# Mixture of slots: the slot maxima reach all partitions through a DRAM row and GpSimd subtracts them, in place of products with a ones row

### What is the reference?

```python
xn = rms_norm(x, gamma_x)
se = rms_norm(slot_embeds, gamma_slot)
logits = jnp.einsum('bsd,etd->bset', xn, se)
dispatch = jax.nn.softmax(logits, axis=1)
slots = jnp.einsum('bsd,bset->betd', xn, dispatch)
h = jax.nn.gelu(slots @ w1, approximate=False)
processed = h @ w2
combine = jax.nn.softmax(logits.reshape(b, s, e * t), axis=-1)
out = jnp.einsum('bnd,bsn->bsd', processed.reshape(b, e * t, d), combine)
```

### What does the change do?

Each step, the four columns of slot maxima are written to a row of 512 numbers in DRAM, and that row is read back into all 128 partitions (`spread_slot_top`, on SyncE's queue). GpSimd subtracts it from the evicted `shifted` tile (`lower`), and ScalarE exponentiates the result, adding back the token's maximum as its bias. The products with the ones row, `top_rows`, `split_top` and `keep_top_row` are gone. TensorE's logits of tiles 2 and 3 wait for VectorE's eviction of the bank in place of the exponential. The slot products run over token tiles 0 to 2 of both halves before tile 3 of either. The diff, cut to its core:

```diff
-                run_steps(sp, step, FIRST_STEP, 3, 13, B + 1)
-                moe.sync(sp)
+                run_steps(sp, step, FIRST_STEP, 3, 13, B)
+                moe.sync(sp, lambda: step(B, B % 2))
...
-    ones = early.take([P], BF16, rows=2)
...
-    top_parts = L.sb("top_parts", [P, T, 2], BF16)
-    top_row = early.take([2, T, P], BF16, rows=2)
-    shifted = late.take([2, E_T])
+    slot_top = early.take([2, E_T])
+    slot_top_laid = nc.dram_tensor("moe_slot_top_laid", [2, E_T], F32).ap()
+    shifted, lowered = late.take([2, E_T]), late.take([2, E_T])
...
         def top_unit(f, fu, i):
             dve.wait_ge(top_mm, 8 * f + i + 1)
+            if i == 0:
+                upto(dve, slot_top_out, 16 * (f - 1))
+            if i == T:
+                upto(dve, weight_ok, 4 * (f - 1))
             nc.vector.reduce_max(top[:, fu, i:i + 1], ps[:, BK_TOP + i % 2, :], AXX).then_inc(top_ok, 1)
...
-        def split_top(f, fu):
-            dve.wait_ge(top_ok, 8 * f + 4)
-            upto(dve, row_mm, f)
-            nc.vector.tensor_scalar(top_parts[:, :, 0], top[:, fu, 0:T], -1.0, None,
-                                    ALU.mult).then_inc(parts_ok, 1)
-            dve.wait_ge(parts_ok, 2 * f + 1)
-            nc.vector.scalar_tensor_tensor(top_parts[:, :, 1], top[:, fu, 0:T], -1.0, top_parts[:, :, 0],
-                                           ALU.mult, ALU.subtract).then_inc(parts_ok, 1)
...
+                    upto(dve, lowered_ok, 4 * s + i - 1)
...
+                top_unit(f, fu, 2)
                 top_unit(f, fu, 3)
-                split_top(f, fu)
...
+        def lower(s, u, i):
+            pool.wait_ge(shifted_ok, 4 * s + i + 1)
+            if i == 0:
+                pool.wait_ge(slot_top_in, 16 * (s + 1))
+            upto(pool, weight_ok, 4 * s + i - 1)
+            nc.gpsimd.tensor_tensor(lowered[:, i % 2, :], shifted[:, i % 2, :], slot_top[:, u, :],
+                                    ALU.subtract).then_inc(lowered_ok, 1)
+
         def step(s, u, attention=None):
             h, g, f, p = s + 3, s + 2, s + 1, s - 1
+            if live(s):
+                lower(s, u, 0)
+                lower(s, u, 1)
+            if s in (0, 1):
+                attention(2 * s)
+            if live(s):
+                lower(s, u, 2)
+                lower(s, u, 3)
             if live(f):
                 take_token(f, 1 - u)
             if live(p):
                 take_rstd(core, pool, ln_y, p)
...
-        with sp.Fori(0, B) as b:
-            sp.wait_ge(x_ok, b + 1)
-            sp.dma_start(dram["out"][b].rearrange("(t p) d -> p t d", p=P),
-                         x[:, b, :, :]).then_inc(stored, 16)
+    def sync(sp, finish_heads):
+        def spread_slot_top(f):
+            sp.wait_ge(top_ok, 8 * f + T)
+            upto(sp, slot_top_in, 16 * (f - 1))
+            sp.dma_start(slot_top_laid[f % 2].rearrange("(t p) -> p t", p=P),
+                         top[:, f % 2, 0:T], allow_slow_non_contiguous=True).then_inc(slot_top_out, 16)
+            sp.wait_ge(slot_top_out, 16 * (f + 1))
+            upto(sp, lowered_ok, 4 * (f - 1))
+            sp.dma_start(slot_top[:, f % 2, :], slot_top_laid[f % 2].partition_broadcast(P)).then_inc(slot_top_in, 16)
+
+        spread_slot_top(0)
+        finish_heads()
+        for b in range(B):
+            if live(b + 1):
+                spread_slot_top(b + 1)
+            if live(b - 1):
+                store(sp, b - 1)
+        store(sp, B - 1)
         sp.wait_ge(stored, 16 * B)
+
+    def store(sp, b):
+        sp.wait_ge(x_ok, b + 1)
+        sp.dma_start(dram["out"][b].rearrange("(t p) d -> p t d", p=P), x[:, b, :, :]).then_inc(stored, 16)
...
-        def dispatch_weights(s, i):
-            act.wait_ge(rank_mm, 4 * s + i + 1)
+        def dispatch_weights(s, u, i):
+            act.wait_ge(lowered_ok, 4 * s + i + 1)
             if i == 0:
                 upto(act, slot_mm, 2 * s)
-            nc.scalar.activation(weight[:, i, :], ps[:, BK_LOGIT + i % 2, :], ACT.Exp).then_inc(weight_ok, 1)
+            nc.scalar.activation(weight[:, i, :], lowered[:, i % 2, :], ACT.Exp,
+                                 bias=top[:, u, T + i:T + i + 1]).then_inc(weight_ok, 1)
...
-        def keep_top_row(f, fu):
-            act.wait_ge(row_mm, f + 1)
-            upto(act, rank_mm, 4 * (f - 1))
-            nc.scalar.copy(top_row[:, fu, :, :], row_ps[0:2, 0:E_T].rearrange(
-                "r (i p) -> r i p", i=T)).then_inc(row_ok, 1)
...
-                    for k in ((0,), (1,), (2, 3), ())[i]:
-                        dispatch_weights(s, k)
+                    for k in ((), (0,), (1,), (2, 3))[i]:
+                        dispatch_weights(s, u, k)
                     act.wait_ge(turned_mm, 4 * s + i + 1)
...
         def logits(s, u, i):
 
             if i >= 2:
-                pe.wait_ge(weight_ok, 4 * s + i - 1)
+                pe.wait_ge(shifted_ok, 4 * s + i - 1)
             nc.tensor.matmul(ps[:, BK_LOGIT + i % 2, :], tokenT[:, u, i * P:i * P + P], slotT[:, :],
-                             start=True, stop=False, skip_group_check=True).then_inc(logit_mm, 1)
-
-        def subtract_top(s, u, i):
+                             start=True, stop=True).then_inc(logit_mm, 1)
+
+        def turn(s, i):
 
             pe.wait_ge(shifted_ok, 4 * s + i + 1)
-            nc.tensor.matmul(ps[:, BK_LOGIT + i % 2, :], ones[:, :], top_row[:, u, :, :], start=False,
-                             stop=True, skip_group_check=True).then_inc(rank_mm, 1)
-
-        def turn(s, i):
-
             upto(pe, combine_ok, 4 * s + i)
             for e in range(T):
                 last = nc.tensor.transpose(ps[:, BK_TURNED, e * P:e * P + P],
                                            shifted[:, i % 2, e * P:e * P + P], core.ident[:, :])
             last.then_inc(turned_mm, 1)
-
...
-        def top_rows(f):
-
-            pe.wait_ge(parts_ok, 2 * (f + 1))
-            for i in range(T):
-                last = nc.tensor.transpose(row_ps[0:2, i * P:i * P + P], top_parts[:, i, :],
-                                       core.ident_bf[:, :])
-            last.then_inc(row_mm, 1)
...
                 logits(s, u, 0)
-                pe.wait_ge(row_ok, s + 1)
                 for i in range(1, T):
                     logits(s, u, i)
-                    subtract_top(s, u, i - 1)
                     turn(s, i - 1)
                     if i == 1 and live(f):
...
-                subtract_top(s, u, 3)
...
-                for j in range(2):
-                    if j == 1:
-                        if live(f):
-                            top_rows(f)
-                        turn(s, 3)
-                    for t in range(T):
-                        if j == 0:
-                            pe.wait_ge(weight_ok, 4 * s + t + 1)
-                        for e in (2 * j, 2 * j + 1):
-                            last = nc.tensor.matmul(wide(e), weight[:, t, e * P:e * P + P], token[:, u, t, :],
-                                                    start=t == 0 and e == 2 * j, stop=t == T - 1,
-                                                    skip_group_check=True)
-                    last.then_inc(slot_mm, 1)
+                for tiles in (range(T - 1), range(T - 1, T)):
+                    for j in range(2):
+                        for t in tiles:
+                            if j == 0:
+                                pe.wait_ge(weight_ok, 4 * s + t + 1)
+                            for e in (2 * j, 2 * j + 1):
+                                last = nc.tensor.matmul(wide(e), weight[:, t, e * P:e * P + P], token[:, u, t, :],
+                                                        start=t == 0 and e == 2 * j, stop=t == T - 1,
+                                                        skip_group_check=True)
+                        if t == T - 1:
+                            last.then_inc(slot_mm, 1)
+                        elif j == 0:
+                            turn(s, 3)
...
```

More of the change, by code:

```diff
@@ L1462, in soft_mixture @@
                                                     L.sem("tokenT_bf_ok"))
[L1463 to L1466, removed]
+    top_mm, top_ok = L.sem("top_mm"), L.sem("top_ok")
+    slot_top_out, slot_top_in = L.sem("slot_top_out"), L.sem("slot_top_in")
+    logit_mm, shifted_ok, lowered_ok, weight_ok = (L.sem("logit_mm"), L.sem("shifted_ok"), L.sem("lowered_ok"),
+                                                   L.sem("weight_ok"))
     turned_mm, combine_ok = L.sem("turned_mm"), L.sem("combine_ok")
@@ L1475, in soft_mixture @@
     warm = L.sb("warm", [P, 1])
-    BK_LOGIT, BK_TOP, BK_ROW, BK_T, BK_TURNED, BK_WIDE = 0, 2, 3, 4, 5, 6
-    row_ps = ps[:, BK_ROW, :].bitcast(BF16)
+    BK_LOGIT, BK_TOP, BK_T, BK_TURNED, BK_WIDE = 0, 2, 4, 5, 6
     def wide(t):
@@ L1571, in step @@
                     top_unit(f, fu, 1)
-                    top_unit(f, fu, 2)
             if live(f):
+                top_unit(f, fu, 2)
                 top_unit(f, fu, 3)
```

(23 more changed lines are left out.)

### What does the profiler show before the change?

The page is one execution under the profiler, slowest core; times in us unless marked ns, Lnnn a source line. Parts: engine busy times, 40 slices in busy tenths (PEclk is TensorE's granted clock), DMA queues, the critical chain, the costliest instruction groups (busy, mean ns, idle before and its releaser), DMA issues.

```text
span 1353.4 us, 29381 instructions
## 1 busy us (share of the span) xinstructions
PE 1236.0 (91%) x10244; PEld 740.4 (55%) x10276; DVE 1101.1 (81%) x3037; ACT 822.6 (61%) x1524; POOL 661.0 (49%) x970
## 2 busy tenths in 40 slices
PE   6999899887889899999999999998999999999996
PEld 3666566665544444444444444443676676676674
DVE  6999998766888899999899999887777777777753
ACT  3444445565458888888788888885444444444443
POOL 4444454566545566666666766655332232232221
PEclk9999999998879999999899999999999999999999
DMA  6100000003225555555555555521000000000000
GB/s 194 33 1 1 1 1 1 3 9 110 67 66 151 154 152 155 164 161 153 153 159 160 161 159 160 152 68 42 9 17 9 9 17 8 9 17 8 9 17 16
DMA packets 79735, 99.23 MB, mean 73 GB/s; under 512 B 11685, under 2 KB 56165, under 8 KB 79589
## 3 DMA queue, kind: packets, MB, share of 16 engines
q1 hardware_dynamic: 79588, 97.36, 24.3%
HBM read 41.69 MB, written 46.66 MB: 65 GB/s over the span
## 4 chain that ended last, share of the span: by engine, by line
PE 67%; DVE 13%; issue 6%; DMA 4%; POOL 4%; ACT 4%; SPq 1%; POOLq 0%; DVEq 0%; ACTq 0%
PE ps L1330 8%; PE ps L1276 6%; PE ps L537 5%; PE ps L1885 4%; PE ps L1929 4%; PE ps L1919 4%; PE ps L1909 4%; PE ps L1818 4%; DVE att_stacks L266 3%; PE ps L1831 3%; PE ps L1290 3%; PE ps L514 2%; ACT att_e L1194 2%; PE ps L524 2%; PE ps L529 2%
## 5 line engine op out<-in xcount | busy, mean ns | idle before, releaser
L1194 ACT ACTIVATE att_e<-ps 128x512 f32<-128x512 f32 x640 | 349.5, 604 | 62.2 <-PE ps L1276 58.5
L1136 POOL TENSOR_SCALAR_AFFINE_SELECT att_e<-att_e 128x512 f32<-128x512 f32 (+1 forms) x320 | 174.1, 545 | 166.4 <-ACT att_e L1194 164.0
L1276 PE MATMUL ps<-att_stacks 50*128 50x384 bf16 (+3 forms) x1024 | 222.7, 310 | 33.6 <-ACT att_e L1194 20.5
L1290 PE MATMUL ps<-att_stacks 48*128 48x384 bf16 (+3 forms) x1024 | 217.7, 310 | 8.7 <-DVE att_top L1009 3.9
L1330 PE MATMUL ps<-att_e,att_v 128*32 128x256 f32 (+2 forms) x2560 | 212.6, 405 | 2.9 <-POOL att_e L1136 0.7
L1276 PEld LDWEIGHTS ps<-att_stacks 50*128 50x128 bf16 x1024 | 66.9, 95 | 215.5 <-issue 108.4
L1006 DVE TENSOR_REDUCE att_top<-ps 128x2 f32<-128x1024 f32 x128 | 155.4, 1218 | 30.0 <-PE ps L1310 27.4
L1008 DVE TENSOR_REDUCE att_top<-ps 128x2 f32<-128x768 f32 x128 | 121.6, 950 | 16.4 <-PE ps L1310 13.6
L1510 DVE TENSOR_REDUCE moe_top<-ps 128x1 f32<-128x512 f32 x128 | 84.4, 681 | 13.1 <-PE ps L1811 9.0
L1310 PEld LDWEIGHTS ps<-att_future_bf 64*128 64x128 bf16 x1280 | 75.6, 98 | 25.5 <-issue 2.8
L1310 PE MATMUL ps<-att_future_bf 64*128 64x128 bf16 (+1 forms) x1280 | 84.4, 209 | 0.0
(11 more groups left out here) (199 smaller groups left out, 2803.3 us busy)
## 6 DMA issues: line engine op xcount, KB each, us to landing
att_stacks<-att_laid_out SPq DMA_DIRECT2D x128, 192.0 KB
att_o_laid<-att_o_groupT SPq DMA_DIRECT2D x64, 256.0 KB, 3.1
att_laid_out<-att_prep SPq DMA_DIRECT2D x32, 384.0 KB, 3.0
att_prep<-att_prep SPq DMA_DIRECT2D x64, 128.0 KB, 2.4
att_laid_out<-att_prep SPq DMA_DIRECT2D x32, 256.0 KB, 3.1
x<-in_x SPq DMA_DIRECT2D x16, 256.0 KB, 3.1
att_laid_out<-att_prep SPq DMA_DIRECT2D x32, 128.0 KB, 2.8
att_o_heads<-att_o_laid SPq DMA_DIRECT2D x16, 256.0 KB, 3.5
```

Source lines behind the costliest of these rows:

```text
L1136: nc.gpsimd.affine_select(blocks, blocks, pattern, ALU.is_ge, 0.0, 0, -1).then_inc(causal_ok, 1)
L1194: nc.scalar.activation(e[:, j, i * N:i * N + N], ps[:, BK_SCORE + i, :], ACT.Exp, scale=DH ** -0.5).then_inc(exp_ok, 1)
L1276: last = nc.tensor.matmul(ps[:, BK_SCORE + i, c:c + N - tile * P], k_stack[rows, u, pair, tile * P:tile * P + P], q_stack[rows, u, pair, t ...
L1290: nc.tensor.matmul(top_bank(n, i)[:, c:c + (qt + 1) * P], q_stack[rows, u, head // 2, qt * P:qt * P + P], k_stack[rows, u, head // 2, 0:(q ...
```

### What were the times without the change?

| what | us |
| --- | --- |
| time, median of 3 runs (lowest to highest) | 1349.53 (1348.42 to 1351.01) |
| the profiled execution's own time | 1355.34 |
| span of the profile | 1353.4 |
| TensorE busy (PE) | 1236.0, 91% |
| VectorE busy (DVE) | 1101.1, 81% |
| ScalarE busy (ACT) | 822.6, 61% |
| GpSimd busy (POOL) | 661.0, 49% |

### What did the forecast say?

The prediction took TensorE to bound the mixture stage: 1.64 - 0.35 = 1.3 us gained a batch, over 16 batches 20 us, so 1349.5 - 20 = 1329 us, between 1321 and 1340.

### Did it help?

| what | before | after |
| --- | --- | --- |
| time, median of 20 runs each, us (lowest to highest) | 1350.25 (1346.33 to 1358.89) | 1346.84 (1341.66 to 1351.18) |
| span of the profiled execution (its own time) | 1353.4 (1355.34) | 1349.1 (1351.18) |
| GpSimd busy, us | 661.0 | 742.7 |
| TensorE busy, us | 1236.0 | 1210.0 |

The account below looks back on a forecast made before the run.

Parts of the forecast that it names:

- What bounds the stage, and what leaves the chain: Mixture stage: TensorE bounds each batch except about 1.2 us of VectorE work; ones-row products and maxima turn leave, about 1.6 us.
- The size of the gain per batch: Mixture batch of 25.4 us: 1.64 us leaves the chain, 0.35 is given back, so 1.3 us is gained.
- The piece given back: End of a batch: slot halves end about 0.5 us apart, so VectorE's second half waits about 0.35 us.
- GpSimd's path in a steady batch: Logit tile to weights: grows from about 1.7 to 2.6 us; last weights about 1 us early, tile 2's just in time.
- the way named to a slower kernel: GpSimd's subtractions beside VectorE's reductions take 2.3 us or so, batch 0.7 us longer, 1361 us; chance of slower 0.09.
- 16 batches: Whole mixture stage: the gain of 1.3 us a batch holds for 16 batches, 20 us in all.
- Two small DMAs, with most of a batch to land in: Added in each mixture batch: two small DMAs, with most of a batch to land in.

### Why was the prediction wrong: the first two steps are not like the other fourteen?

- **What bounds the stage, and what leaves the chain.** The forecast said that TensorE bounds a mixture batch and that four products with the ones row (1.33 us) and the turn of the maxima (0.31 us) leave its chain. Right: both are gone from it, and a steady batch fell from 25.40 to 23.75 us. But the chain no longer stays on TensorE: ahead of the slot products of tile 2 it runs over two of ScalarE's exponentials, 1.28 us, in which TensorE ran eight slot records and then waited 0.19 us.
- **The size of the gain per batch.** Forecast 1.3 us (1.64 less 0.35), measured 1.65. From the step's start to the last slot product the chain became 1.92 us shorter (12.66 to about 10.74), not 1.64. Other products next to the removed ones also take less time on the chain: the f32 turns 0.39 us less (three of a batch's four groups 0.44 us each, where each took 0.59 behind a product with the ones row), the bf16 products for the maxima 0.16 and the f32 logits 0.15. Against that, the slot products with the detour over ScalarE take 0.46 us more (3.78 to 4.24). The forecast had neither term. The piece given back, because the two slot halves now end close together, was 0.27 us (VectorE's work after the last slot product 0.84 to 1.11 us), against 0.35 forecast.
- **GpSimd's path in a steady batch.** The forecast had the last weights about 1 us early and those of tile 2 just in time. Right: the last exponential ended at 1112.08 us, about 1.3 us ahead of its first product (an estimate from its place among the 20 slot records that start at 1111.91), and TensorE waited 0.19 us for tile 2. GpSimd's 128x512 subtraction took 1.30 us, close to the 1.27 us taken for it; that it would take some 2.3 us beside VectorE, the way named to a slower kernel, did not happen. ScalarE's exponential took 0.72 us, not 0.60.
- **The step that failed: "16 batches".** The forecast multiplied the gain of a steady batch by 16, as if all batches of the mixture were alike. In the 14 steady steps the gain was 23.1 us, above the 20 us forecast for all. Steps 0 and 1 lost 21.5 us (54.4 to 75.9), and this is the main cause of the small result. They also carry the end of the attention layer, and there GpSimd's new subtractions stand in one program with that layer's work. With the late subtractions moved ahead of the attention layer's last layer-norm scale, and nothing else changed, the kernel took 1331.6 us, 0.9873 of the kernel before on the same chip (1348.0), where the change as made has 0.9964: TensorE's waits for the held-back weights fell from 5.1 and 6.4 us to 0.2 and 0.3.
- **"Two small DMAs, with most of a batch to land in".** Right from step 2 on: the write starts at 1111.20 us, the read at 1120.51, and GpSimd takes the row at 1129.51, after a wait for VectorE's eviction and not for the row. Wrong for the first batch, whose row starts on its way at 927.60 us, only 7.6 us before GpSimd comes to the first subtraction (941.11 less its wait of 5.88): write and read took 9.9 and 3.4 us, and the projection of the attention layer waited 9.0 us for GpSimd instead of 1.4. With the row written in pieces of 16 bytes, and nothing else changed, the write took 1.9 us and the kernel 1341.6 us. With that and the late subtractions moved together it took 1327.9 us. That this lies so near the forecast of 1329 us is in part luck: in its trace the mixture stage gained 24.7 us (23.1 in 14 steps, 1.6 in the first two), not the 20 of the forecast, while the median is 20.2 us below the kernel before.
- **What the sum had no term for: the clock.** After each of TensorE's three waits in steps 0 and 1 (8.96, 5.14 and 6.43 us) the mean granted clock was 0.50 to 0.68 of full over the next 5 us or so. Set against the same pieces at the full clock, the pieces of the chain that ran then took about 6 us longer (4.7 in step 0, 1.4 in step 1). Waits of 19 us (7.5, 5.1 and 6.4 beyond those of before) and these 6 us make 25; the two steps without them would have gained 3.3 us, and lost 21.5: a difference of 24.8.

GpSimd worked through its program in order, and that is the mechanism: its subtraction of tile 2 in step 0 followed the layer-norm scale at 955.15 us, although its input was ready at 949.50 and the engine stood idle until 953.90. The Trainium skill ("PSUM — Partial Sum Buffer", Engine vs sequencer instructions) has the queues of ScalarE, VectorE and GpSimd as strict FIFO; for GpSimd the trace agrees.

Of the two causes, moving the late subtractions alone took 13.9 us off the first two steps, the 16-byte write alone 5.6, and both together 23.1; most of the rest is products that no longer ran at a lowered clock. What stays open: why the turns and the logits are shorter on the chain, and why a wait of 2.92 us was followed by a lowered clock in one run and not in the other. Times of whole kernels vary more than these stages: the first mixture step began anywhere between 923.3 and 935.3 us in the six profiled executions, so stage lengths within a trace are firmer than medians of 4 runs.

### What carries over to other kernels?

When work moves to an engine with idle time, read its program in every stage where it shares that engine with another layer, above all where two layers overlap, and ask of each new instruction what stands ahead of it and what waits behind it. Multiply a per-iteration gain only by the iterations whose trace looks like the one that it was read from. The first iteration of a pipeline may have no earlier one in which to hide a transfer, as here. A wait on TensorE can cost more than its length: behind each wait of 4.4 us or more in these runs, the next products ran at a lowered clock.

### What did the runs show of the hardware that was not expected?

- Writing 2 KB to DRAM in 512 pieces of 4 bytes took 9.9 us for the first batch and 7.4 to 10.0 us for the others; in 128 pieces of 16 bytes it took 1.9 us, and 1.4 to 3.5 for the others (from the start of the write's issue to that of the read, which waits for it). The Trainium skill ("DMA: Bandwidth & Descriptors", Why small descriptors are slow (HBM only)) names a fixed overhead for each packet and each DMA operation; that agrees in direction with these times.
- After TensorE waits of 5.1 to 9.4 us the mean granted clock was 0.50 to 0.68 of full over the next 5 us or so of products, and after one of 4.4 us it was 0.57 over the next 3.4 us. After a wait of 2.9 us it was 1.00 in the run with the late subtractions moved and the 16-byte write, and 0.61 over the next 4 us in the run with the 16-byte write alone.
- The bf16 products for the slot maxima, with their 128 stationary columns taken at a stride of 4 instead of side by side, left the steady batch at 23.75 us (in the run with the 16-byte write alone).
